# Layer biases in a weight row against a ones row of transposed x, five packed weight loads, weights prepared behind the first projection

**Profile.** One profiled execution on the slowest core, in us unless ns is written; L12 is line 12 of the kernel. 1 busy time (PEld: TensorE's weight loads), 2 busy tenths in 40 slices (PEclk: granted clock), 3 DMA queues, 4 the chain that ended last, 5 costly groups with the idle time before them and its releaser, 6 DMA issues. The chain is left out here.

```text
span 537.3 us, 14238 instructions
## 1 busy us (share of the span) xinstructions
PE 489.8 (91%) x3986; PEld 417.2 (78%) x4017; DVE 409.0 (76%) x1563; ACT 447.0 (83%) x1327; POOL 327.5 (61%) x714
## 2 busy tenths in 40 slices
PE   1485899999999999999999999999999999999880
PEld 1364678888898888888888888888888888888660
DVE  0547888888888888888888889888888888666641
ACT  1233799999999999999999999999999999899740
POOL 1041446656766666666777766666667777665573
PEclk9999899999999999999999999999999999999996
DMA  4321111111211111212121211122222100000111
GB/s 103 112 78 41 40 41 41 51 50 51 60 54 38 39 52 60 62 60 61 60 61 60 57 35 44 47 61 60 60 60 60 32 21 21 22 21 22 41 30 39
DMA packets 38428, 27.01 MB, mean 50 GB/s; under 512 B 3792, under 2 KB 38352, under 8 KB 38352
## 3 DMA queue, kind: packets, MB, share of 16 engines
q1 hardware_dynamic: 38352, 26.10, 16.2%
HBM read 17.70 MB, written 8.39 MB: 49 GB/s over the span
## 5 line engine op out<-in xcount | busy, mean ns | idle before, releaser
L1157 POOL TENSOR_SCALAR x<-y,minus_mean,rstd 128x128 f32<-128x128 f32 x256 | 129.3, 515 | 8.1 <-issue 6.8
L1132 POOL TENSOR_SCALAR ve<-stats 128x2 f32<-128x2 f32 x128 | 24.5, 192 | 173.6 <-DVE stats L877 166.7
L753 ACT ACTIVATE p<-p,nmax 128x256 f32<-128x256 f32 x256 | 127.2, 510 | 0.3 <-DVE nmax L966 0.3
L966 DVE CUSTOM_DVE_ANT_0 p<-ps,neg 128x256 f32<-128x256 f32 x256 | 90.8, 420 | 32.5 <-PE ps L509 32.5
L1139 POOL TENSOR_TENSOR rstd<-ve,minus_half 128x2 f32<-128x2 f32 x128 | 96.3, 752 | 0.0
L762 ACT COPY p2T<-ps 128x512 f32<-128x512 f32 x128 | 69.0, 602 | 12.6 <-PE ps L520 12.6
L520 PE MATMUL ps<-ident,p 128*128 128x128 f32 x512 | 66.4, 273 | 0.6 <-ACT p L753 0.6
L520 PEld LDWEIGHTS ps<-ident,p 128*128 128x128 f32 x512 | 57.7, 141 | 0.9 <-issue 0.8
L877 DVE BATCH_NORM_STATS2 stats<-y 128x6 f32<-128x256 f32 x128 | 49.3, 420 | 2.4
L753 ACT ACTIVATION_READ_ACCUMULATOR p<-p,nmax 128x1 f32 x256 | 51.0, 199 | 0.0
L659 ACT COPY xT<-ps 128x256 f32<-128x256 f32 x96 | 35.9, 375 | 12.6 <-PE ps L392 10.8
(11 more groups left out here) (133 smaller groups left out, 1222.8 us busy)
## 6 DMA issues: line engine op xcount, KB each, us to landing
adj_in<-in_adj_dram SPq DMA_DIRECT2D x32, 256.0 KB, 2.7
xT<-in_xT_dram SPq DMA_DIRECT2D x32, 128.0 KB, 2.6
x_in<-in_x_dram SPq DMA_DIRECT2D x32, 128.0 KB, 2.1
x_aside<-x SPq DMA_DIRECT2D x32, 128.0 KB, 2.0
out_dram<-x SPq DMA_DIRECT2D x32, 128.0 KB, 2.1
w_in<-in_L_gnn_W_dram SPq DMA_DIRECT2D x4, 64.0 KB, 2.2
cols<-in_L_gnn_a_dram SPq DMA_DIRECT2D x4, 0.5 KB, 2.0
w_in<-in_L_gnn_a_dram SPq DMA_DIRECT2D x1, 64.0 KB, 2.3
```

Of the source, the lines that this page charges most:

```text
L753: last = nc.scalar.activation(p2(n)[:, k, a, :], p2(n)[:, k, a, :], ACT.Exp, bias=nmax2(n)[:, k, a:a + 1], scale=-1.0, accum_out=sum2(n)[: ...
L966: last = nc.vector.tensor_tensor_reduce(p2(n)[:, k, a, :], bank("sc2", n, a)[:, k * N:(k + 1) * N], neg2(n)[:, k, :], -1.0, HIGHEST, ALU.a ...
L1157: last = nc.gpsimd.tensor_scalar(dst[:, k, :], y_t[layer](n)[:, k, :], minus_mean[layer](n)[:, k:k + 1], rstd[layer](n)[:, k:k + 1], ALU.a ...
```

**Old kernel.**

| | before |
|---|---|
| median of 3 runs | 539.88 us |
| profiled execution, device time | 539.37 us |
| its span in the profile | 537.3 us |
| TensorE (PE) busy | 489.8 us, 91% |
| ScalarE (ACT) busy | 447.0 us, 83% |
| VectorE (DVE) busy | 409.0 us, 76% |
| GpSimd (POOL) busy | 327.5 us, 61% |
| mean DMA rate | 50 GB/s |

**Computes.**

```python
x = norm(x + gat0(x, adj))        # Wh = x W^T; e = leaky_relu(s1 + s2^T); softmax over adj; att @ Wh
x = norm(x + gat1(x, adj))        # h = x W; logits = Ax^T + Ay + (h a_12) h^T; softmax; elu(x W_1 + (att x) W_2)
x = norm(x + attention2(x, adj))  # q = x Wq + bq, k = x Wk + bk, v = x Wv + bv; 4 heads; relu(out Wo + bo)
x = norm(x + relational3(x, adj)) # loop relation: (x W^T + b_loop) * sigmoid((x W^T) Wg^T + bg_loop), summed where adj == 1
```

**Modification.**

- The transposed x of layers 1 to 3 gets a ones row: x1, x2 and x3 carry a 129th column of ones, and the transpose takes columns 1 to 128. A matrix `lift` (shifted identity, first row -1) turns each weight into one that fits this form, and a product with `last_row` adds the bias as its last row. The first column of x is given by the others, since a normed row sums to zero.
- With that `hg3` loses its bias products; q and k, and the ReLU of layer 1, are written by one ScalarE instruction each instead of two; `xw1` has 256 columns instead of 257 and uses one PSUM bank instead of two.
- Weights come transposed and packed from the host: one load ahead of the first graph, five behind it.
- `setup_later` moves from ahead of `xT1` to behind `s2_rows` of the first graph; `setup_biases` splits one bias row instead of two, ahead of `s0` instead of `h1`.
- `PLAN` is new on all engines.

```diff
-    "sync": [("load", -926), ("aside", 8981), ("store", 11940)],
+    "sync": [("load", -56), ("aside", 7895), ("store", 10433)],
...
-    "xw1": [("a", "xw_sb"), ("a", "xw_sb")],
+    "xw1": [("a", "xw_sb")],
...
-                if n == 0:
-                    for dst, src in loads[W0_LOADS:]:
+                if n == WEIGHTS_AFTER:
+                    sp.wait_ge(sem("dve_setup"), 2)
+                    for dst, src in weight_loads:
                         sp.dma_start(dst, src).then_inc(sem("weights_loaded"), 16)
...
             def setup():
-                pe.wait_ge(sem("consts_ready"), 1)
-                pe.wait_ge(sem("w0_loaded"), 16 * W0_LOADS)
-                pe.transpose(ps[:, 0, 0:P], w_in[:, W0, :], ident[:, :])
-                pe.matmul(ps[:, 0, P:P + 2], w_in[:, W0, :], cols[:, A1:A2 + 1],
-                          start=True, stop=True).then_inc(sem("setup_pe"), 1)
+                pe.wait_ge(sem("w0_loaded"), 16)
+                pe.matmul(ps[:, 0, 0:2], first_w[:, W0], first_w[:, 0:2], start=True, stop=True)\
+                    .then_inc(sem("setup_pe"), 1)
+
+            def lifted(o, w, bias=None):
+                last = pe.matmul(o, lift[:, :], w, start=True, stop=(bias is None))
+                if bias is not None:
+                    last = pe.matmul(o, last_row[:, :], bias, start=False, stop=True)
+                return last
...
+                lifted(ps[:, 1, 2 * D:3 * D], l3_w[:, WLT], bias_rows[:, 3 * D:4 * D])
+                lifted(ps[:, 2, 0:3 * D], l2_w[:, WQKV], bias_rows[:, 0:3 * D]).then_inc(sem("setup_pe"), 1)
...
-                    last = pe.transpose(o[:, k * P:(k + 1) * P], src(n)[:, k, :], ident[:, :])
+                    last = pe.transpose(o[:, k * P:(k + 1) * P], src(n)[:, k, 1:D + 1], ident[:, :])
...
                 last.then_inc(sem("s2_ps"), 1)
+                if n == 0:
+                    setup_later()
...
             def xT1_(n):
-                if n == 0:
-                    setup_later()
                 transpose_x(1, n, x1)
...
-                    pe.matmul(o[:, k * 2 * D:(k + 1) * 2 * D], xT3(n)[:, k * P:(k + 1) * P], hg_w[:, :],
-                              start=True, stop=False)
-                    last = pe.matmul(o[:, k * 2 * D:(k + 1) * 2 * D], ones_bf[:, :], hg_parts[:, :],
-                                     start=False, stop=True)
+                    last = pe.matmul(o[:, k * 2 * D:(k + 1) * 2 * D], xT3(n)[:, k * P:(k + 1) * P], hg_w[:, :],
+                                     start=True, stop=True)
...
             def relu1(n):
-                act.wait_ge(sem("xw_sb"), n + 1)
                 act.wait_ge(sem("z_ps"), n + 1)
                 free(act, "relu", n, "e1_ready")
-                for k in range(T):
-                    last = nc.scalar.activation(relu(n)[:, k, :], bank("z1", n)[:, k * N:(k + 1) * N], ACT.Relu,
-                                                bias=xw1(n)[:, k, D:D + 1], scale=(1.0 - SLOPE) / SLOPE)
-                last.then_inc(sem("relu_ready"), 1)
+                nc.scalar.activation(relu(n).rearrange("p t n -> p (t n)"), bank("z1", n), ACT.Relu,
+                                     scale=(1.0 - SLOPE) / SLOPE).then_inc(sem("relu_ready"), 1)
...
-                nc.scalar.activation(qT(n), o[:, 0:N], ACT.Identity, bias=cols[:, BQS:BQS + 1], scale=SCALE)
-                nc.scalar.activation(kT(n), o[:, N:2 * N], ACT.Identity, bias=cols[:, BK:BK + 1])\
-                    .then_inc(sem("qk_sb"), 1)
+                nc.scalar.copy(qkT(n).rearrange("p a n -> p (a n)"), bank("qk2", n)).then_inc(sem("qk_sb"), 1)
...
             def s0(n):
+                if n == 0:
+                    setup_biases()
                 dve.wait_ge(sem("agg_ps0"), n + 1)
...
             def h1(n):
-                if n == 0:
-                    setup_biases()
                 dve.wait_ge(sem("rsum1_ready"), n + 1)
```

More of the change, by code:

```diff
@@ L56 @@
 FIRST_BANK = {"a": 0, "b": 4}
+WEIGHTS_AFTER = 0
 PSUM_USES = {
@@ L138, in build @@
         minus_half = sb("minus_half", [P, T])
[L139 to L144, removed]
+        lift = sb("lift", [P, P])
+        last_row = sb("last_row", [P, P])
+        first_w = sb("first_w", [P, 2 * D + 2])
+        l1_w = sb("l1_w", [P, 4 * D + 2])
+        l2_w = sb("l2_w", [P, 4 * D])
+        l3_w = sb("l3_w", [P, 2 * D])
+        bias_rows = sb("bias_rows", [P, 5 * D])
+        bo_row = sb("bo_row", [P, D])
+        w0_w = first_w[:, 0:D + 2]
+        l1_part = sb("l1_part", [P, 2, P])
+        ax_row = sb("ax_row", [P, P])
+        g_part = sb("g_part", [P, P])
         M1 = sb("M1", [P, P])
[L146 to L149, removed]
+        xw_w = sb("xw_w", [P, 2 * D])
+        qkv_w = sb("qkv_w", [P, 3 * D])
         hg_w = sb("hg_w", [P, 2 * D])
-        hg_bias = sb("hg_bias", [P, 2 * D])
-        ones_row = sb("ones_row", [P, P])
         ones_bf = sb("ones_bf", [P, P], BF16)
         bo_parts = sb("bo_parts", [P, D], BF16)
-        hg_parts = sb("hg_parts", [P, 2 * D], BF16)
-        low_parts = sb("low_parts", [P, 3, 2 * D], BF16)
+        low_parts = sb("low_parts", [P, 3, D], BF16)
         excess_col = sb("excess_col", [P, B])
@@ L234, in build @@
         out_v = out.rearrange("b (t p) d -> b p t d", p=P)
[L235 to L250, removed]
-        ]
-        W0_LOADS = 3
-        WEIGHTS_LOADED = 16 * (len(loads) - W0_LOADS)
+        W0 = slice(D + 2, 2 * D + 2)
+        W1L, A12T, W_12, L1A1, L1A2 = (slice(0, D), slice(D, 2 * D), slice(2 * D, 4 * D), slice(4 * D, 4 * D + 1),
+                                       slice(4 * D + 1, 4 * D + 2))
+        WQKV, WO = slice(0, 3 * D), slice(3 * D, 4 * D)
+        WLT, WGLT = slice(0, D), slice(D, 2 * D)
+        weight_loads = [
+            (l1_w[:, :], t["l1_w"]), (l2_w[:, :], t["l2_w"]), (l3_w[:, :], t["l3_w"]),
+            (bias_rows[0:1, :], t["bias_rows"][:, 0:5 * D]),
+            (bo_row[:, :], t["bias_rows"][:, 5 * D:6 * D].broadcast_to((P, D))),
+        ]
+        WEIGHTS_LOADED = 16 * len(weight_loads)
         spare = [p2_all[:, k].rearrange("p t h n -> p (t h n)") for k in range(RING["p2"])]
@@ L263, in part @@
                                                        **dict(zip(names, shape)))
-        rel_w = part(0, 0, [2, 2 * D])
+        rel_w = part(2, 0, [3, 2 * D])
+        rel_in = part(2, 768, [9, P])
+        rel_row = part(4, 1280, [1, 2 * D])
         rel_adj = adj_in(0)
@@ L329, in store @@
                 sp.dma_start(out_v[n], x4(n)).then_inc(sem(f"stored{n % RING['x4']}"), 16)
-            for dst, src in loads[:W0_LOADS]:
-                sp.dma_start(dst, src).then_inc(sem("w0_loaded"), 16)
+            sp.dma_start(first_w[:, :], t["first_w"]).then_inc(sem("w0_loaded"), 16)
             run("sync", {"load": load, "aside": aside, "store": store})
@@ L338, in _ @@
             with if_relations(sp):
-                for k, w in enumerate(rel_weights):
-                    sp.dma_start(w_in[:, k, :], w).then_inc(sem("rel_w_loaded"), 16)
+                sp.dma_start(rel_in, t["rel_w"].rearrange("k p d -> p k d")).then_inc(sem("rel_w_loaded"), 16)
+                sp.dma_start(rel_row[:, 0, :], t["bias_rows"][:, 3 * D:5 * D].broadcast_to((P, 2 * D)))\
+                    .then_inc(sem("rel_w_loaded"), 16)
                 with sp.Fori(0, B) as g:
@@ L368, in setup_later @@
+            def lifted(o, w, bias=None):
[3 more added lines that the diff above has]
+                return last
             def setup_later():
+                pe.wait_ge(sem("consts_ready"), 2)
+                pe.wait_ge(sem("lift_ready"), 1)
                 pe.wait_ge(sem("weights_loaded"), WEIGHTS_LOADED)
                 pe.wait_ge(sem("weights_ready"), 1)
-                for k, w in enumerate((W1L, A12, WGL, WL)):
-                    last = pe.transpose(ps[:, 0, k * P:(k + 1) * P], w_in[:, w, :], ident[:, :])
@@ L373, in setup_later @@
[L373 to L377, removed]
-                    .then_inc(sem("setup_pe"), 1)
-                pe.wait_ge(sem("setup_t_sb"), 2)
@@ L380, in setup_later @@
-                pe.matmul(ps[:, 2, 0:P], wT[:, 0, :], wT[:, 3, :], start=True, stop=True)\
+                pe.matmul(ps[:, 0, 0:P], l1_w[:, W1L], lift[:, :], start=True, stop=True)
+                pe.matmul(ps[:, 0, P:2 * P], l3_w[:, WLT], lift[:, :], start=True, stop=True)\
+                    .then_inc(sem("setup_pe"), 1)
+                lifted(ps[:, 1, 0:2 * D], l1_w[:, W_12])
+                lifted(ps[:, 1, 2 * D:3 * D], l3_w[:, WLT], bias_rows[:, 3 * D:4 * D])
+                lifted(ps[:, 2, 0:3 * D], l2_w[:, WQKV], bias_rows[:, 0:3 * D]).then_inc(sem("setup_pe"), 1)
@@ L381, in setup_later @@
+                pe.wait_ge(sem("setup_sb"), 1)
+                pe.matmul(ps[:, 3, 0:P], l1_w[:, A12T], l1_part[:, 0, :], start=True, stop=True)
+                pe.matmul(ps[0:1, 3, P:2 * P], l1_w[:, L1A1], l1_part[:, 0, :], start=True, stop=True)
```

(153 more changed lines are left out.)

82 lines of the change are left out of this document (37 added, 45 removed), and 32 rows, old and new, of tables (PLAN, RING).

**Predicted.** TensorE, busy 99.63 of 100 us, was taken as the body's limit, so only its work counts there. From 539.9 us, 7 for the bias products and 12 net at the start leave 521 us, 8 in 10 between 511 and 531.

**Effect.** Run time went down by 3.9%.

| | before | after |
|---|---|---|
| median | 539.98 us (4 runs) | 518.98 us (4 runs) |
| ratio, 95% interval | | 0.9613 [0.9585, 0.9641] |
| span of the profiled execution | 537.3 us | 516.9 us |
| TensorE busy | 489.8 us, 91% | 478.7 us, 93% |
| ScalarE busy | 447.0 us, 83% | 425.1 us, 82% |

The rows on layer 3 divide the 20.4 us between the spans: 11.9 are there by the time the first graph reaches layer 3, 8.6 come in the 31 graphs behind it, and the end gives nothing. The distance of two graphs is steady for the first 24 graphs (7.3 of the 8.6 us); behind them the pipeline empties and the distances get shorter (the other 1.3).

What follows compares the result with a forecast made beforehand.

Steps and rivals of the forecast that it cites:

- The bias products: In `hg3`, per graph: two 256-column bf16 products leave TensorE, 0.11 us each, 0.22 us per graph, about 7 us for 32.
- The new order: New order of all engines' programs: no gain counted, named only as the strongest way to a loss, to 547 us.
- The transfers: At the start: the second graph's projection waits 5.3 us for an input queued behind 18 weight loads; should go or shrink.
- The split: At the start: splitting two bias rows on VectorE holds TensorE 4.9 us; half of it or more leaves.
- The identity: At the start: the first product waits 9.2 us for it; now only the first transpose does, worth about 2 us.
- The preparation: At the start: 5.2 us gained ahead of x1's first transpose, against 4 to 5 us at the new place, part hidden.
- The sum: Start: shorter waits give together about 16 us, against 4 to 5 us for the moved preparation, partly hidden; net 12 us.
- The end: The tail, a chain of the last graph: left as it is, no gain counted.
- The loss of 0.8 us per graph: Body: shorter distances between stages make TensorE wait; 32 graphs give back 26 us, 547 us; chance of slower 0.04.

**Why the prediction held, and which step of it missed.**

The forecast was 521 us, in a range of 511 to 531; the kernel takes 519.0 us, ratio 0.9613. The main cause is that TensorE, which has no gap in the body, got 0.32 us less to do per graph, and that the start became 11.9 us shorter (to the first graph's layer 3). Of the 21.0 us, undoing single parts finds 6.7 for the bias products, 5.6 for the split of the bias rows, 4.5 for the new order and 3.5 for the fewer transfers; the place of the weight preparation costs 3.6, and 4.3 are left that no run divides.

- **The bias products.** The forecast took 0.11 us for each of the two products that a graph no longer needs, from the distance of the starts and not from the record of 0.27 us, so 7 us for 32 graphs. With the products put back alone the kernel took 525.7 us, 6.7 more, and two graphs stood 14.65 us apart in place of 14.43. This step held, mechanism and size. With the records' 0.27 us it would have been 17 us.
- **The new order.** Two graphs came 0.32 us closer, of which the products explain 0.22. The forecast had no gain from the order; it kept it only as the way to a loss. With the old order of the steps put back alone the kernel took 523.5 us, 4.5 more. In its trace 2.2 us of that are in the body, 0.09 us per graph, 2.3 at the end, where the pipeline empties, and 0.9 in the start. TensorE waited in the body of neither. What differs there is which products stand beside those of 32 rows or columns: the same product holds the engine 0.06 to 0.10 us longer there than elsewhere.
- **The transfers.** The forecast counted the 5.3 us wait for the second graph's input as gone. On a kernel that had the preparation and the split of the bias rows at their old places, 13 further transfers ahead of that input brought back a wait of 5.9 us and delayed the first graph's layer 3 by 4.5 us; the median rose by 3.5 us (3.2 with the transfers put back alone). Right mechanism, over-sized by 1 to 2 us.
- **The split.** The forecast gave half of its 4.9 us wait or more. Split as before, in two rows ahead of VectorE's first step `h1`, TensorE's wait for the first x2, the first graph's input to layer 2, rose from 3.0 to 8.9 us and the kernel took 5.6 us more (521.0 against 515.4, both with the preparation at its old place). Right way, too small by up to 3 us.
- **The identity.** The forecast took 2 us, since only the first transpose waits for it now. That transpose starts at 9.4 us, before at 12.1. No run undoes this alone; it is in the 4.3 us.
- **The preparation: the step that missed.** The forecast took 5.2 us as gained at the old place and set 4 to 5 us against them at the new one, part of it hidden under VectorE's masks: about even, or a small gain. With the preparation put back at its old place alone, the kernel took 515.4 us, so the move cost 3.6 us. At the new place it holds TensorE from 11.00 to 18.97 us, 8.0 us and not 4 to 5. ScalarE does its part in order, so that the first graph's exponentials start at 18.81 us though their maxima are there at 12.7: only the 1.7 us up to then are hidden. At the old place the preparation takes TensorE 6.2 us, of which 2.4 pass before the first normed x1 is ready. The early place delays the first transpose of x1, with which layer 1 begins, by 2.1 us and leaves TensorE a wait of 4.5 us ahead of it, behind which the granted clock is 0.50 and the same products take 1.5 us longer; 2.1 and 1.5 are the 3.6. What TensorE's and ScalarE's part cost separately was not run.
- **The sum.** The net of 12 us for the start was met by 11.9, but by errors that cancelled, which is luck: the preparation was too good by 4 to 5 us and the transfers by 1 to 2, the split too small by up to 3, and the 4.3 us that no run divides stand against 2 for the identity. These 4.3 are what is left of the 15.5 us between the kernel before and one with the number of transfers, the split and the preparation as before (524.5 us), once bias products (6.7) and order (4.5) are taken off. The merged evictions, the weights that come transposed and the earlier first transpose are in them; in that kernel the first aggregation of layer 0 starts at 20.2 us, before at 22.6.
- **The end.** From the last aggregation of layer 3 it is as it was, 12.6 us before and 12.8 after. The loss of 0.8 us per graph, named as the way to 547 us, did not come; TensorE is busy 100.00 of 100 us.

**What to carry to other kernels.**

In a pipeline whose orders are fixed, work that is done once is cheap only where no engine that it uses has the first item's chain waiting; look at what the chain needs next on each of them, not on the fullest alone. Price a product in a full TensorE stream by the distance of the starts: the record of the bias product read 0.27 us, and putting it back added 0.11. And when a change has many parts, undo each alone: this one holds a part that costs 3.6 us under a gain of 21.

**What the runs showed of the hardware.**

The same products ran at two speeds in the start. The four instructions of the first layer's projection (L431) took 1.21 us at 4.59 us and 0.61 us at 22.75 us, the four of the preparation on L367 1.49 us at 11.99 in the kernel after and 0.98 at 22.14 with the preparation back at its old place; so part of the 8.0 us that the preparation holds TensorE is this slowness. The windows of the kernel after (columns as above) read PEclk 1.00 for the stretches of both speeds, so the granted clock does not tell them apart, and no run settles what made the early ones slow. A later slow stretch it does tell: behind the wait of 4.54 us it reads 0.50, which is the 1.2 GHz level, and the eight instructions of an aggregation of layer 0 (L419) take 1.93 us in place of 1.13.

```profile
0.00:10.00 10.00, 2.41 (x8) 1.73 (x8) 1.77 (x13) 1.88 (x4) 1.96 (x11) 1.00 0.71 205
10.00:16.00 6.00, 5.08 (x16) 3.81 (x16) 4.18 (x12) 0.76 (x2) 2.05 (x3) 1.00 0.36 107
16.00:25.00 9.00, 6.00 (x41) 4.49 (x39) 3.58 (x14) 5.61 (x18) 0.00 (x0) 1.00 0.06 15
...
30.00:32.00 2.00, 2.00 (x11) 2.00 (x10) 1.01 (x3) 1.28 (x3) 0.70 (x1) 0.50 0.12 40
```

A bf16 product of 256 columns adds 0.110 us to a full stream (14.652 - 14.431 us, halved). The Trainium skill, page "TensorE: Matmul & The Clock Gate", section "Back-to-back issue gap", has N/2.4 + 2.5 ns for the isolated gap of one product at full clock, an estimate of 109 ns for 256 columns; the run agrees.

Beside products of 32 rows or columns a full-size group holds the engine 0.06 to 0.10 us longer than elsewhere: 0.49 us against 0.43 for four transposes of p behind the 32-row products, 0.55 against 0.45 for a projection there, 0.97 against 0.87 for the projections of layer 3 behind the 32-column products. The Trainium skill, page "TensorEngine Tiling (Array Packing)", section "Key Properties", says that a change of the tiling mode drains the engine. The lost time stands at each such change here, in both orders; that a drain is its cause is not shown by a run.
